# Query, key and value projections of an attention layer in three split terms

**Profile.** How to read it: one execution, slowest core, us unless ns; L and a number is a source line. 1 busy time by engine, 2 the same in 40 slices (tenths; PEclk the granted TensorE clock), 3 DMA queues, 4 the chain that set the end, 5 groups by cost and what they waited for, 6 DMA issues and landing times. The chain is left out here.

```text
span 1954.1 us, 43323 instructions
## 1 busy us (share of the span) xinstructions
PE 1838.0 (94%) x14542; PEld 1451.7 (74%) x14542; DVE 1485.5 (76%) x2206; ACT 1180.9 (60%) x2458; POOL 665.1 (34%) x655
## 2 busy tenths in 40 slices
PE   5899999999999996899999999999849999999997
PEld 4565555555555553788888888888739999999997
DVE  6888998899988996877877778787626666666664
ACT  2577667776677764466666666666535555555553
POOL 3244444444444534434343434333201111111111
PEclk9999999999999996899999999999969999999998
DMA  3233333333333332000000000000031222222221
GB/s 96 97 127 112 113 120 120 118 110 118 117 126 105 116 97 57 1 1 0 0 0 0 0 0 0 0 0 0 1 97 58 79 88 75 72 72 78 87 77 46
DMA packets 104940, 126.16 MB, mean 65 GB/s; under 512 B 27840, under 2 KB 70464, under 8 KB 104896
## 3 DMA queue, kind: packets, MB, share of 16 engines
q1 hardware_dynamic: 86912, 102.72, 16.4%
q0 software_dynamic: 17408, 22.61, 3.8%
q10 hardware_dynamic: 576, 0.26, 0.1%
HBM read 56.54 MB, written 9.44 MB: 34 GB/s over the span
## 5 line engine op out<-in xcount | busy, mean ns | idle before, releaser
L420 DVE TENSOR_REDUCE a_top<-a_s 128x4 f32<-128x1024 f32 x256 | 309.0, 1209 | 79.8 <-PE a_s L665 79.7
L525 ACT ACTIVATE a_e<-a_t 128x512 f32<-128x512 f32 x512 | 276.5, 592 | 147.7 <-PE a_t L679 143.4
L430 DVE SCALAR_TENSOR_TENSOR a_e<-a_e,a_w_t 128x1024 f32<-128x1024 f32 x256 | 324.8, 1270 | 4.8 <-ACT a_e L525 4.8
L1770 ACT ACTIVATE c_hid<-c_pH,c_b 128x256 f32<-128x256 f32 x256 | 107.4, 471 | 187.6 <-PE c_pH L1833 187.2
L1010 POOL TENSOR_TENSOR b_decayed<-b_table,b_mod_t 128x1024 f32<-128x1024 f32 x64 | 119.8, 1894 | 207.1 <-ACT b_mod_t L1228 207.1
L1394 PE MATMUL b_pS<-b_gated_t,b_decayed 128*128 128x256 f32 x768 | 183.4, 389 | 1.6 <-issue 0.4
L694 PE MATMUL a_v<-a_e,a_v_pad 128*32 128x256 f32 x2048 | 165.4, 396 | 11.8 <-DVE a_e L430 8.6
L1833 PE MATMUL c_pH<-c_x_hi,c_w_hi 128*128 128x256 f32 x512 | 149.9, 293 | 21.2 <-DVE c_w_lo L1735 21.1
L660 PE MATMUL a_s<-a_absent,a_eye 64*128 64x512 bf16 x1024 | 156.8, 385 | 6.7 <-DMA a_absent<-a_absent 5.5
L1394 PEld LDWEIGHTS b_pS<-b_gated_t,b_decayed 128*128 128x128 f32 x768 | 142.2, 192 | 24.1 <-issue 7.1
L665 PE MATMUL a_s<-a_st 63*128 63x256 f32 x1024 | 152.3, 376 | 0.0
(11 more groups left out here) (253 smaller groups left out, 5155.7 us busy)
## 6 DMA issues: line engine op xcount, KB each, us to landing
a_st<-a_split SPq DMA_DIRECT2D x384, 128.0 KB, 2.2
a_xs<-in_xT SPq DMA_DIRECT2D x32, 256.0 KB, 2.7
x_all<-in_xT SPq DMA_DIRECT2D x32, 256.0 KB, 3.2
a_r_rep<-a_r_rows POOLq DMA_DIRECT2D x64, 128.0 KB, 3.7
c_we<-in_we SPq DMA_DIRECT2D x32, 256.0 KB, 2.7
c_key_t<-in_keyT SPq DMA_DIRECT2D x32, 256.0 KB, 3.1
c_value<-in_key SPq DMA_DIRECT2D x32, 256.0 KB, 2.7
out<-c_y POOLq DMA_DIRECT2D x32, 256.0 KB, 3.2
```

Source lines behind the costliest of these rows:

```text
L420: dve.tensor_reduce(top[:, qc, half].rearrange("p (r j c) -> p r j c", r=2, j=2)[:, :, cc], ps_s[g % 2][:], AX.X, ALU.max)\
L430: dve.scalar_tensor_tensor(out=buf[:], in0=buf[:], scalar=BIG, in1=w_t[par][:, kc].unsqueeze(1).to_broadcast([P, 4, S]), op0=ALU.min, op1= ...
L525: act.activation(e[g % E_BUFS][:, 2 * r:2 * r + 2], ps_t[r][:], ACT.Exp).then_inc(exp_done, 1)
L1770: ins = act.activation(hid[r % 2][:, i], pH[r][:, i], ACT.Gelu, bias=b1[:, 2 * r + i:2 * r + i + 1])
```

**Timings so far.**

| | before |
|---|---|
| median of 3 runs | 1954.44 us (1953.74 to 1956.07) |
| profiled execution: own time, span | 1956.5 us, 1954.1 us |
| TensorE (PE) busy | 1838.0 us, 94% |
| VectorE (DVE) busy | 1485.5 us, 76% |
| ScalarE (ACT) busy | 1180.9 us, 60% |
| GpSimd (POOL) busy | 665.1 us, 34% |
| one ScalarE pass over 128x512 (L525), mean | 592 ns |
| mean granted clock | 0.975 of full speed |

**Task.**

```python
def proj(W, b):
    return (x @ W.T + b).reshape(Bb, Ss, H, DH).transpose(0, 2, 1, 3)
Q, K, V = (proj(Wq, bq), proj(Wk, bk), proj(Wv, bv))
lam = LAMBDA_MAX * jnp.exp(-ALPHA * u_prev.reshape(Bb))
use_sparse = lam >= SPARSE_THRESHOLD
scores = jnp.einsum('bhqd,bhkd->bhqk', Q, K) * scale
bias = lam[:, None, None, None] * prior_bias[None, None]
dense_out = jnp.einsum('bhqk,bhkd->bhqd', jax.nn.softmax(scores + bias, axis=-1), V)
...
out = jnp.where(use_sparse[:, None, None, None], sparse_out, dense_out)
return out @ Wo.T + bo
```

**Modification.** The weights wq, wk and wv and every batch of x are split into a high part, a copy to fp32r, and a low part, the difference. Each f32 product of a projection becomes three fp32r products (high by high, and the two of high by low). x of a batch goes through one staging tile, from which ScalarE makes the high part and GpSimd the low one. The value projection and its copy out of PSUM come one group earlier. To make room, tiles of the mask's set-up (off_t, cnt_t, dense_w, sparse_w, absent, msk_u, idx_f, cnt, the staging tile) share memory with the second layer's tables and weights.

```diff
-    wq, wk, wv = ahead.wsoma, ahead.wtemp, ahead.wout
-    full = ahead.wg[:].rearrange("p (a c) s -> p a c s", c=C)
+    wq_lo, wk_lo, wv_lo = (sb(n + "_lo", [P, C, D], F32R) for n in ("wq", "wk", "wv"))
+    wq_hi, wk_hi, wv_hi = (sb(n + "_hi", [P, C, D], F32R) for n in ("wq", "wk", "wv"))
...
-    xs = [sb(f"xs{i}", [P, C, S], F32) for i in range(2)]
+
+    full = ahead.wg[:].rearrange("p (a c) s -> p a c s", c=C)
+    xs, cnt = ahead.wsoma, ahead.wtemp
+    off_t, cnt_t, dense_w, sparse_w = (ahead.scratch[:, i] for i in range(4))
+    absent = ahead.bl_rep[:].rearrange("p c a d -> p c (a d)").bitcast(BF16)
+    msk_u = ahead.tiles["wn1"][:].bitcast(U8)
+    idx_f = ahead.tiles["blend_t"]
+    xs_hi = [sb(f"xs_hi{i}", [P, C, S], F32R) for i in range(2)]
+    xs_lo = [sb(f"xs_lo{i}", [P, C, S], F32R) for i in range(2)]
...
+        def staged(n):
+
+            sp.wait_ge(xs_lo_done, n)
+            sp.dma_start(xs[:], t["xT"][bass.ds(n, 1)].rearrange("o (k p) s -> p (o k) s", p=P)
+                         if not isinstance(n, int) else t["xT"][n].rearrange("(k p) s -> p k s", p=P)).then_inc(d_xs, 16)
+
+        staged(1)
+        staged(2)
...
+            if stage:
+                staged(n + 3)
...
+        def low_weight(i, low, w, high):
+
+            pool.wait_ge(scaled, 3 + i)
+            pool.tensor_tensor(low[:], w[:], high[:].bitcast(F32), ALU.subtract).then_inc(w_lo_done, 1)
+
+        def low_xs(n, par):
+
+            pool.wait_ge(xs_hi_done, n + 1)
+            pool.tensor_tensor(xs_lo[par][:], xs[:], xs_hi[par][:].bitcast(F32), ALU.subtract).then_inc(xs_lo_done, 1)
+
...
+            if stage:
+                after_weigh(n, 6)
+                low_xs(n + 3, 1 - par)
...
+        low_weight(0, wq_lo, wq, wq_hi)
+        low_xs(0, 0)
+        low_weight(1, wk_lo, wk, wk_hi)
+        low_xs(1, 1)
+        low_weight(2, wv_lo, wv, wv_hi)
...
+        def high_xs(n, par):
+            act.wait_ge(d_xs, 16 * (n + 1))
+            if not (isinstance(n, int) and n < 2):
+                act.wait_ge(proj_v, n - 1)
+            act.activation(xs_hi[par][:], xs[:], ACT.Copy).then_inc(xs_hi_done, 1)
+
+        act.activation(wq_hi[:], wq[:], ACT.Copy).then_inc(scaled, 1)
+        high_xs(0, 0)
+        for high, w in ((wk_hi, wk), (wv_hi, wv)):
+            act.activation(high[:], w[:], ACT.Copy).then_inc(scaled, 1)
+
...
-                if g == 4 and maxi:
+                if g == 3 and maxi:
                     values(n + 1, 1 - par)
+                if g == 5 and stage:
+                    high_xs(n + 3, 1 - par)
...
         def project_q(n, par):
-            pe.wait_ge(d_xs[par], landed(n, par))
+            pe.wait_ge(xs_lo_done, n + 1)
             if isinstance(n, int) and n < 2:
                 at_least(pe, v_done, n)
             else:
                 pe.wait_ge(mrow_done[1], n - 1)
+            product(n, par, wq_lo, wq_hi).then_inc(proj_q, 1)
+
+        def product(n, par, w_lo, w_hi):
+
+            terms = [(a, b, k) for k in range(C) for a, b in ((w_hi, xs_hi[par]), (w_lo, xs_hi[par]), (w_hi, xs_lo[par]))]
             for m in range(C):
-                for k in range(C):
-                    ins = pe.matmul(bank[:, m], wq[:, k, m * P:m * P + P], xs[par][:, k], start=(k == 0), stop=(k == C - 1))
-            ins.then_inc(proj_q, 1)
+                for i, (a, b, k) in enumerate(terms):
+                    ins = pe.matmul(bank[:, m], a[:, k, m * P:m * P + P], b[:, k], start=(i == 0), stop=(i == len(terms) - 1))
+            return ins
 
         def project_k(n, par):
             pe.wait_ge(qf_done, C * (n + 1))
-            for m in range(C):
-                for k in range(C):
-                    ins = pe.matmul(bank[:, m], wk[:, k, m * P:m * P + P], xs[par][:, k], start=(k == 0), stop=(k == C - 1))
-            ins.then_inc(proj_k, 1)
+            product(n, par, wk_lo, wk_hi).then_inc(proj_k, 1)
 
...
-            for k in range(C):
-                ins = pe.matmul(bank[:, m], xs[par][:, k, m * P:m * P + P], wv[:, k], start=(k == 0), stop=(k == C - 1))
+            terms = [(a, b, k) for k in range(C) for a, b in ((xs_hi[par], wv_hi), (xs_hi[par], wv_lo), (xs_lo[par], wv_hi))]
+            for i, (a, b, k) in enumerate(terms):
+                ins = pe.matmul(bank[:, m], a[:, k, m * P:m * P + P], b[:, k], start=(i == 0), stop=(i == len(terms) - 1))
...
-                if maxi and g in (3, 4):
-                    project_v(n + 1, 1 - par, g - 3)
+                if maxi and g in (2, 3):
+                    project_v(n + 1, 1 - par, g - 2)
...
+    scratch = sb("scratch", [P, 4, C, S])
+    tiles["wout"] = scratch[:, 3]
+    table = scratch[:, 0:3].rearrange("p i c (a d) -> p (i c a) d", d=TRACES)
```

More of the change, by code:

```diff
@@ L84, in attention_layer @@
     raw_v = [[sb(f"raw{par}{half}", [P, C, S], F32) for half in range(2)] for par in range(2)]
+    wq, wk, wv = raw_v[0][0], raw_v[0][1], raw_v[1][0]
     den, rden = sb("den", [P, 32], F32), sb("rden", [P, 32], F32)
@@ L94, in attention_layer @@
     idx_i = sb("idx_i", [P, C, K_SPARSE], I32)
-    idx_f = sb("idx_f", [P, C, K_SPARSE], F32)
     val_u = sb("val_u", [P, C, K_SPARSE], U8)
-    val_f = sb("val_f", [P, C, K_SPARSE], F32)
+    val_f = mix[:].rearrange("p n f -> p (n f)")[:, 0:C * K_SPARSE].rearrange("p (c j) -> p c j", c=C)
     hot = e_all[:].bitcast(BF16).rearrange("p i a (b s) -> p (i a b) s", s=S)
-    cnt = sb("cnt", [P, C, S], F32)
-    cnt_t = sb("cnt_t", [P, C, S], F32)
-    absent = sb("absent", [P, C, S], BF16)
     absent2 = sb("absent2", [P, C, 2, S], BF16)
@@ L104, in attention_layer @@
     eye = [sb(f"eye{i}", [P, 2, P], BF16) for i in range(2)]
-    msk_u = sb("msk_u", [P, C, S], U8)
-    off_t = sb("off_t", [P, C, S], F32)
-    dense_w, sparse_w = sb("dense_w", [P, C, S], F32), sb("sparse_w", [P, C, S], F32)
     w_t = [sb(f"w_t{i}", [P, C, S], F32) for i in range(2)]
@@ L118, in attention_layer @@
     hot_done, hot_mm, setup_mm = sem("hot"), sem("hot_mm"), sem("setup_mm")
-    d_xs, d_x = [sem("d_xs0"), sem("d_xs1")], sem("d_x")
+    d_xs, d_x = sem("d_xs"), sem("d_x")
     stack_free = [sem("stack_free0"), sem("stack_free1")]
@@ L132, in attention_layer @@
     pool_seen = zero
+    w_lo_done, xs_hi_done, xs_lo_done = sem("w_lo"), sem("xs_hi"), sem("xs_lo")
     def batches(eng, body):
-        body(0, 0, True, True, False)
+        body(0, 0, True, True, True, False)
         for n in range(1, 4):
[L138 to L144, removed]
+            body(n, n % 2, True, True, True, True)
+        if NB > 8:
+            with pairs(eng, 4, NB - 4) as n:
+                body(n, 0, True, True, True, True)
+                body(n + 1, 1, True, True, True, True)
+        body(NB - 4, 0, True, True, True, True)
+        body(NB - 3, 1, False, True, True, True)
+        body(NB - 2, 0, False, False, True, True)
+        body(NB - 1, 1, False, False, False, True)
     STACK_DMAS = TERMS * 2
@@ L166, in _ @@
             sp.dma_start(bias[:, i], t[name]).then_inc(d_w, 16)
+        sp.dma_start(xs[:], t["xT"][0].rearrange("(k p) s -> p k s", p=P)).then_inc(d_xs, 16)
         for w, name in ((wq, "wq"), (wk, "wk"), (wv, "wv"), (wo, "wo")):
             sp.dma_start(w[:], t[name].rearrange("(k p) e -> p k e", p=P)).then_inc(d_w, 16)
-        for n in range(2):
-            sp.dma_start(xs[n][:], t["xT"][n].rearrange("(k p) s -> p k s", p=P)).then_inc(d_xs[n], 16)
         sp.dma_start(msk_u[:], t["maskT"].rearrange("(k p) s -> p k s", p=P)).then_inc(d_mask, 16)
@@ L191, in _ @@
         place_max(0, 0, 0)
[L193 to L197, removed]
         def body(n, par, stage, proj, maxi):
@@ L210, in body @@
                 place_max(n + 1, 1 - par, 0)
-            if stage:
-                staged(n + 3, 1 - par)
-        staged(2, 0)
         body(0, 0, True, True, True)
@@ L224, in _ @@
         body(NB - 1, 1, False, False, False)
+        sp.wait_ge(set_up, READY)
         for name in TRACE_TABLES:
@@ L229, in _ @@
             sp.dma_start(ahead.tiles[name][:], trace_source(t, name)).then_inc(ahead.d_in, 16)
-        for name, used, last in (("wg", lo_done, 2 * NB), ("wsoma", proj_q, NB), ("wtemp", proj_k, NB), ("wout", proj_v, NB)):
+        for name, used, last in (("wtemp", set_up, READY), ("wsoma", xs_lo_done, NB), ("wg", lo_done, 2 * NB), ("wout", w_ready, NB)):
             sp.wait_ge(used, last)
@@ L314, in spread, with body @@
                                r_rows[:, half].unsqueeze(1).to_broadcast([4, DH, C * S])).then_inc(d_rep, 16)
+        def low_weight(i, low, w, high):
[4 more added lines that the diff above has]
+            pool.tensor_tensor(xs_lo[par][:], xs[:], xs_hi[par][:].bitcast(F32), ALU.subtract).then_inc(xs_lo_done, 1)
         def after_weigh(n, g):
             at_least(pool, p_done, n * GROUPS + g)
-        def body(n, par, proj, maxi, finish):
+        def body(n, par, stage, proj, maxi, finish):
             if proj:
@@ L354, in _ @@
         masks(1, 1)
+        low_xs(2, 0)
         weights(0, 0)
```

(17 more changed lines are left out.)

**Predicted.** The prediction took TensorE to set the pace in the attention stage. From 1954.4 us it took 27 us for shorter products, added 3 us at the start, giving 1930 us, and put it at 1927 us, range 1912 to 1940 us.

**Outcome.** New time over old: 0.998, so close to no change.

The changed kernel takes 1951.54 us (median of 22 runs, 1948.55 to 1957.08) against 1955.28 us for the kernel before (22 runs): ratio 0.998, interval 0.9975 to 0.9986, so 3.7 us less. The forecast was 1927 us with a range of 1912 to 1940 us.

What follows compares the result with a forecast made beforehand.

Steps and rivals of the forecast that it cites:

- TensorE sets the pace, since it has next to no idle time: Attention stage: a batch takes 21.8 us at TensorE's pace, while VectorE, idle 2.3 us for scores, could run it in 19.5.
- Nearly all of the 0.9 us counts, 27 us in 30 batches: Attention batches: TensorE falls to about 20.9 us, still above VectorE's 19.5 us, so about 27 us come off.
- The price of the products: Projections: three fp32r products take 0.36 us against 0.435 us for one f32 product, saving 0.9 us a batch over twelve.
- the 0.19 us at a block's ends: Four projection blocks a batch: about 0.19 us each for the change of kind; saving 1.7 us a batch if it went too.
- its sum of 1930 us: Whole kernel: 1954.4 - 27 + 3 = 1930 us, put at 1927 us since part of each block's 0.19 us may go.
- The added passes fit idle time: Split of x: ScalarE's added copy (0.6 us) and GpSimd's subtraction (1.46 us) fit those engines' idle time.
- The rival: Attention: GpSimd's extra work and later reciprocal rows make a batch 0.2 us longer, time 1963 us; chance of slower 0.04.
- The start loses some 3 us: Kernel start: two GpSimd subtractions ahead of the first product cost some 3 us.

**Why the prediction was wrong.**

The forecast was 1927 us with a range of 1912 to 1940 us, and the kernel takes 1951.5 us, in place of 1955.3 us.

**The main cause.** TensorE's removed work lies mostly where it isn't what the batch waits for. TensorE gave up 0.92 us a batch; the batch became 0.31 us shorter (21.90 to 21.59 us). A batch goes through eight groups, and in each VectorE takes row maxima and then weighs, that is, multiplies the exponentials by the mask's weights. The 0.92 us went like this, by starts on VectorE averaged over the batches between 180 and 680 us:

- the q block is 0.30 us shorter, and 0.29 us of it counts;
- the k block is 0.30 us shorter, and 0.15 us counts. TensorE puts q and k into the same bank of PSUM, where its sums land, and in both kernels k starts 0.04 to 0.07 us after ScalarE has copied q out. That copy didn't come 0.30 us earlier: k starts 0.51 us after the start of the scores ahead of it where it was 0.37 us, and 0.33 us is the distance with nothing to wait for;
- the v blocks are 0.32 us shorter, and nothing counts. In their old place, groups 3 and 4, VectorE sets the pace and never waits. In the new one TensorE's group lasts 2.49 us against VectorE's 2.27 us, which opens two waits of 0.22 us;
- of these 0.44 us the batch gets back about 0.37 us, as VectorE's weighings of groups 2 and 3, starting later, meet less of GpSimd's passes; a weighing further on loses 0.05 us to the new pass for x. Without that pass the 0.05 us come back there and go again in the wait behind k.

**TensorE sets the pace, since it has next to no idle time.** This is the step that failed. The idle time was read rightly (TensorE is busy 590.91 of 597 us, which the rows named beside that step don't show), but not what it means. In the kernel before, a group with the q or the k block needs 3.5 us or more of TensorE and VectorE waits 1.2 us; in the other groups VectorE goes on without a gap, and TensorE, though shown busy, has time in hand. The trace before said so: VectorE's 2.3 us of idle time a batch were exactly two waits, not a thin spread. Only work ahead of such a wait could bring them down. Removing 0.96 us more of TensorE's work from v brought 0.08 us a batch (1949.15 us), while putting v back in its old place brought 0.07 us (1949.7 us), and moving it in the f32 kernel cost 0.33 us a batch (1965.6 against 1956.3 us).

**Nearly all of the 0.9 us counts, 27 us in 30 batches.** This followed from that step and fell with it. The term was 0.31 us a batch, some 7.7 us between the third and the twenty-eighth batch.

**The price of the products was right.** 0.435 us an f32 product and 0.12 us an fp32r one held, and the 0.19 us at a block's ends did not go, so nothing stood behind the 3 us by which the forecast lay under its sum of 1930 us. The Trainium skill's page FP8 and Floating Point Precision, under TensorE Precision Notes, has true FP32 as four passes through the array; the trace's ratio is 0.435 / 0.12 = 3.6, near that, with the block's ends in neither number.

**The added passes fit idle time.** Right: without the copy and the subtraction for x the kernel took 1952.75 us and a batch the same 21.59 us. The rival, a batch 0.2 us longer through GpSimd's extra work, did not come.

**The start loses some 3 us.** The first q product starts at 17.19 us in place of 13.81 us, the first weighing at 62.48 in place of 60.00 us, but by the third batch's product the loss is 157.46 - 155.92 = 1.5 us.

**What lies outside the forecast.** The attention ends 5.7 us earlier, the span is only 3.2 us shorter. The third layer's products, whose code is the same, take 1923.2 - 1446.8 = 476.4 us before and 1920.5 - 1441.4 = 479.1 us after. The windows over the layer's first 40 us (columns: stretch, length, TensorE, its loading, VectorE, ScalarE, GpSimd, granted clock, DMA share, GB/s), before and then after, have the clock at 0.94 and 0.87:

```profile
1445.00:1485.00 40.00, 36.11 (x273) 35.26 (x274) 26.20 (x42) 18.82 (x39) 5.33 (x3) 0.94 0.26 81
```

```profile
1440.00:1480.00 40.00, 36.56 (x258) 35.80 (x259) 23.66 (x38) 18.84 (x39) 5.33 (x3) 0.87 0.23 70
```

In both kernels TensorE does nothing in the stretch 20 to 10 us ahead of the layer, and the granted clock is 0.50 there (1.2 GHz). In the layer's first and second 10 us its mean is 0.84 and 1.00 before, 0.71 and 0.83 after. That makes some 3 and 9 us at the lower level, and by this estimate 3 us lost.

Over all eight profiles of this case the layer takes 476.4 us in three and 478.7 to 479.1 us in five. Whether the change has a hand in it is open. Both kernels with f32 projections are among the three, and of the six with split ones only that with v in one term, which differs from the changed one in the attention alone. Over all runs the mean granted clock is 0.9736 for the changed kernel (22 runs) and 0.9751 for the kernel before (the 26 runs beside the experiments), and the medians differ by 3.7 us where the attention ends 5.7 us earlier.

**Left open.** With the high by high products alone for q and k, 1.92 us less of TensorE's work, only 0.89 us a batch came off (1917.95 us): 0.95 us behind q, nothing behind k, and a little lost further on. An order in which ScalarE copies q before its passes for the mask, or a second bank for k, was not tried; what either would bring isn't shown.

**What to carry to other kernels.**

Where two engines hand work to and fro, divide the batch into its groups and look in the timeline for the waits of the less busy engine: only work ahead of these waits is worth removing from the busier one, and only up to the point where a third engine holds the next step (here ScalarE's copy of q: 0.15 of k's 0.30 us counted). Where the less busy engine never waits, its own length counts: 0.42 us a batch with GpSimd's passes beside it gone. A busy share of 99% doesn't show which groups an engine paces. Move a block only into a group where its engine has time in hand, and see which other engine's passes then fall beside which.

**What the runs showed of the hardware.**

VectorE's weighing, a pass with two inputs in SBUF, is held up by a GpSimd pass that started before it. Two passes of GpSimd in the kernel before, in its timeline, are those beside the weighings at 502.51 and 504.95 us:

```profile
501.54 1.27 POOL L263 TENSOR_TENSOR a_w_t<-a_dense_w,a_sparse_w 128x512 f32<-128x512 f32 x1 [2.01 <-DVE a_e L430]
502.75 0.59 POOL L287 DMA_DIRECT2D a_den_rows<-a_raw  x1
504.13 1.27 POOL L273 TENSOR_TENSOR a_split<-b_wg,a_split 128x512 fp32r<-128x512 f32 x1 [0.79 <-DVE a_e L430]
```

The passes end at 502.81 and 505.40 us, the weighings at 503.89 and 506.49 us: 1.08 and 1.09 us later both times, however much they overlapped (0.30 and 0.45 us). The timeline of GpSimd after the change has the same two passes:

```profile
498.26 1.28 POOL L269 TENSOR_TENSOR a_w_t<-b_scratch 128x512 f32<-128x512 f32 x1 [1.88 <-DVE a_e L455]
...
500.91 1.27 POOL L279 TENSOR_TENSOR a_split<-b_wg,a_split 128x512 fp32r<-128x512 f32 x1 [0.83 <-DVE a_e L455]
```

The first ends at 499.54 us, when the weighing of 499.46 us has hardly begun, and that one takes its 1.22 us; the second ends at 502.18 us, and the weighing of 501.95 us ends 1.08 us later. A row maximum that reads PSUM runs beside the same passes in its usual 1.21 to 1.23 us. Over the batches between 180 and 680 us of both kernels, each weighing that a GpSimd pass overlaps by more than 0.1 us ends 1.07 to 1.09 us after the pass (83 of them).

It goes the other way too. After the change, VectorE's product of values and reciprocals, also with two inputs in SBUF, is under way when GpSimd's next pass starts, and that pass takes 1.65 us in place of 1.27:

```profile
503.19 0.68 DVE L469 TENSOR_TENSOR a_att<-a_raw,a_r_rep 128x512 f32<-128x512 f32 x1
```

```profile
503.35 1.65 POOL L279 TENSOR_TENSOR a_split<-b_wg,a_split 128x512 fp32r<-128x512 f32 x1 [0.62 <-DVE a_e L455]
```

In all the hold on the weighings is 0.42 us a batch, 12.6 us of the kernel: 1949.68 against 1937.1 us with and without these passes. The Trainium skill's page SBUF — State Buffer, section Who interferes with whom, says that a VectorE instruction with two SBUF inputs contends with a GpSimd instruction that reads SBUF. It calls their shared port pair an exclusive lock and has the order of issue decide who blocks. The traces agree both ways: 1.38 and 1.54 us in place of 1.21 where GpSimd came first, 1.65 us in place of 1.27 where VectorE did.
